# Soft MoE: transposing the exponentials by DMA in place of TensorE

### Which function is being tuned?

```
logits   = einsum('bnd,des->bnes', x_n, mu_n)
dispatch = softmax(logits, axis=1)                    # over tokens
combine  = softmax(logits.reshape(B, N, E*S), axis=-1)  # over slots
slot_in  = einsum('bnd,bnes->besd', x_ln, dispatch)
h        = gelu(einsum('besd,edh->besh', slot_in, W1) + b1)
slot_out = einsum('besh,ehd->besd', h, W2) + b2
out      = einsum('bsd,bns->bnd', slot_out.reshape(B, E*S, D), combine)
```

### Which lines change?

All 64 tile transposes of a batch become DMAs from SyncE, from SBUF to SBUF, each one 128x128 tile of f16 (32 KB), each adding 16 to one semaphore. They start when the piece of the exponentials is there and, from the second batch on, when the `mix` of the batch before has ended. TensorE's transposes, the copies of VectorE and ScalarE and their semaphores go. `mix` waits for all 64 DMAs of its batch ahead of its first group; the next batch's exponentials wait for the same count; `slots_out(b, 0)` now waits only for the banks' last reader.

```diff
+            for b in range(B):
+                if b:
+                    sp.wait_ge(s["mix"], 2 * b)
+                for q in range(NQ):
+                    sp.wait_ge(s["exp_lo"], NQ * b + q + 1)
+                    for e in range(4 * q, 4 * q + 4):
+                        for part in range(2):
+                            for j in range(2):
+                                sp.dma_start(expl_t[:, part, e, j * P:(j + 1) * P], expl_parts[:, part, j, e * P:(e + 1) * P], transpose=True).then_inc(s["et"], 16)
             for i in range(NT):
                 sp.wait_ge(x["acc"], NA * (i + 1))
...
-            def transposes(b, g):
-
-                q, j = g // 2, g % 2
-                pe.wait_ge(s["exp_lo"], NQ * b + q + 1)
-                if g >= 2:
-                    pe.wait_ge(s["et_act" if j else "et_dve"], NQ * b + q)
-                elif b:
-                    pe.wait_ge(s["so_dve"], NQ * b)
-                out = bank[2 + j].bitcast(F16)
-                for part in range(2):
-                    for n in range(4):
-                        t = pe.transpose(out[:, (4 * part + n) * P:(4 * part + n + 1) * P], expl_parts[:, part, j, (4 * q + n) * P:(4 * q + n + 1) * P], k.ident_half[:, :])
-                t.then_inc(s["et"], 1)
...
             def slots_out(b, q):
                 n0 = NQ * b + q
-                if q == 0:
-                    pe.wait_ge(s["et_dve"], NQ * (b + 1))
-                    pe.wait_ge(s["et_act"], NQ * (b + 1))
-                else:
+                if n0:
                     pe.wait_ge(s["so_dve"], n0)
...
             def mix(b, q):
                 pe.wait_ge(s["so_dve"], NQ * b + q + 1)
                 if q == 0:
+                    pe.wait_ge(s["et"], 16 * TILES * (b + 1))
                     pe.wait_ge(s["div"], NQ * (b + 1))
...
-            def copy_t(b, g):
-
-                q, j = g // 2, g % 2
-                if b:
-                    act.wait_ge(s["mix"], 2 * b)
-                act.wait_ge(s["et"], 2 * NQ * b + g + 1)
-                act.activation(expl_t[:, :, 4 * q:4 * q + 4, j * P:(j + 1) * P], bank[2 + j].bitcast(F16).rearrange("p (a e n) -> p a e n", a=2, e=4), ACT.Copy).then_inc(s["et_act"], 1)
...
             def exp_hi(b, q):
...
-                    act.wait_ge(s["et"], 2 * NQ * b)
+                    act.wait_ge(s["et"], 16 * TILES * b)
```

More of the change, by code:

```diff
@@ L1405, in phase_moe_experts @@
              ("load load_w load_b2 half ones beta seed seed_hi seed_in t stat var sd rstd shifted ident norm_d norm_a sq sqr l2 unit_t unit_hi unit_lo "
-              "log drained top max topc gt gr all below weight exp exp_hi exp_lo tok_hi tokw rowr rows et et_dve et_act "
+              "log drained top max topc gt gr all below weight exp exp_hi exp_lo tok_hi tokw rowr rows et "
               "slot in_dve in_act den den_out hid div gelu out so_act so_dve mix x3 dve").split()}
         PAIRS = ((0, 0), (0, 1), (1, 0))
+        TILES = 4 * E2
         block = ctx.enter_context(nc.Block())
@@ L1731, in _ @@
                 ahead(0)
-                transposes(b, 0)
-                transposes(b, 1)
                 conditioned(block_keys)
                 ahead(1)
-                transposes(b, 2)
-                transposes(b, 3)
                 slots_in(b, 1)
@@ L1742, in _ @@
                 ahead(2)
-                transposes(b, 4)
-                transposes(b, 5)
                 ahead(3)
-                transposes(b, 6)
-                transposes(b, 7)
                 slots_in(b, 2)
@@ L1926, in _ @@
                 in_(b, 0)
-                copy_t(b, 1)
-                copy_t(b, 3)
                 conditioned(key_squares)
@@ L1932, in _ @@
                 conditioned(row_exp)
-                if not more:
-                    copy_t(b, 5)
-                    copy_t(b, 7)
                 gelu(b, 0)
-                if more:
-                    copy_t(b, 5)
-                    copy_t(b, 7)
                 in_(b, 2)
@@ L2021, in row_scales @@
                 dve.tensor_scalar(row_inv[:, :], row_inv[:, :], 1.0 / (ESC * TSC), None, ALU.mult).then_inc(s["rows"], 1)
[L2023 to L2029, removed]
             def in_(b, q):
@@ L2255, in _ @@
                 ahead(0)
-                copy_t(b, 0)
                 ahead(1)
-                copy_t(b, 2)
                 conditioned(key_dot)
@@ L2265, in _ @@
                 ahead(2)
-                copy_t(b, 4)
                 ahead(3)
-                copy_t(b, 6)
                 conditioned(row_attn)
```

### What did one profiled run look like?

The page is one execution under the profiler, slowest core; times in us unless marked ns, Lnnn a source line. Parts: engine busy times, 40 slices in busy tenths (PEclk is TensorE's granted clock), DMA queues, the critical chain, the costliest instruction groups (busy, mean ns, idle before and its releaser), DMA issues. The chain is left out here.

```text
span 911.6 us, 31782 instructions
## 1 busy us (share of the span) xinstructions
PE 828.7 (91%) x13031; PEld 602.4 (66%) x13031; DVE 547.6 (60%) x2086; ACT 388.6 (43%) x1683; POOL 208.4 (23%) x397
## 2 busy tenths in 40 slices
PE   6677896769999999999999999986699999988998
PEld 4566554647878788887888888763366565766754
DVE  7999879645655444444444444447666656565587
ACT  5777567423333333333333333334445354544411
POOL 1000000395223666422222222236000000000100
PEclk9999899955555555555555555557799999989999
DMA  8600000000000000000000000003000000000000
GB/s 238 227 1 0 1 0 1 14 2 3 4 3 3 4 3 4 3 4 3 3 3 3 3 3 4 3 14 122 0 1 1 2 1 1 1 1 1 1 24 23
DMA packets 10443, 16.74 MB, mean 18 GB/s; under 512 B 2970, under 2 KB 8330, under 8 KB 9867
## 3 DMA queue, kind: packets, MB, share of 16 engines
q1 hardware_dynamic: 10152, 14.91, 5.1%
q10 hardware_dynamic: 162, 0.01, 0.0%
HBM read 13.87 MB, written 1.05 MB: 16 GB/s over the span
## 5 line engine op out<-in xcount | busy, mean ns | idle before, releaser
L1146 PEld LDWEIGHTS psum<-parts,w_hh_parts 128*128 128x128 f16 x8192 | 241.3, 104 | 90.2 <-DVE parts L1271 89.7
L1146 PE MATMUL psum<-parts,w_hh_parts 128*128 128x4 f16 (+1 forms) x8192 | 261.5, 168 | 3.7 <-DVE parts L1271 3.3
L1059 POOL TENSOR_SCALAR values<-hot,gated_parts 128x256 f16<-128x256 f16 x256 | 122.3, 479 | 246.9 <-DVE parts L1275 231.4
L1190 PE MATMUL psum<-values,hot 128*128 128x256 f16 x512 | 170.2, 436 | 7.0 <-POOL values L1059 7.0
L1210 ACT ACTIVATE r_gate<-psum 128x8 f32<-128x8 f32 x256 | 46.3, 181 | 248.9 <-PE psum L1146 248.9
L1268 DVE TENSOR_TENSOR_SCAN n_in<-r_gate,psum 128x24 f32<-128x24 f32 x256 | 52.2, 204 | 141.2 <-ACT r_gate L1210 141.0
L1271 DVE TENSOR_TENSOR_SCAN parts<-k_gate,steps 128x24 f16<-128x24 f32 x256 | 55.3, 216 | 82.4 <-ACT steps L1217 82.4
L1116 PE MATMUL psum<-w,w_ih_parts 128*128 128x64 f16 x576 | 90.2, 321 | 0.0
L1190 PEld LDWEIGHTS psum<-values,hot 128*128 128x128 f16 x512 | 75.6, 181 | 7.1 <-issue 7.1
L362 PE MATMUL psum<-hit,ones_bf 128*128 128x64 bf16 x1024 | 49.0, 200 | 18.0 <-DVE hit L477 17.9
L1215 ACT ACTIVATE k_gate<-psum 128x8 f32<-128x8 f32 x256 | 46.1, 180 | 37.4 <-PE psum L1146 0.2
(11 more groups left out here) (340 smaller groups left out, 1270.5 us busy)
## 6 DMA issues: line engine op xcount, KB each, us to landing
w<-in_w_dram SPq DMA_DIRECT2D x2, 1024.0 KB, 11.2
mu_unit<-in_mu_dram SPq DMA_DIRECT2D x1, 2048.0 KB, 19.0
bw<-in_bw_dram SPq DMA_DIRECT2D x2, 1024.0 KB, 20.3
moe_w<-in_moe_w_dram SPq DMA_DIRECT2D x2, 1024.0 KB, 6.2
x_tok<-in_x_dram SPq DMA_DIRECT2D x4, 256.0 KB, 3.6
x_chan<-in_x_chan_dram SPq DMA_DIRECT2D x1, 1024.0 KB, 8.3
out_dram<-junk SPq DMA_DIRECT2D x8, 128.0 KB, 1.7
w_ih<-in_w_ih_dram SPq DMA_DIRECT2D x1, 768.0 KB, 5.9
```

The lines of the kernel that those rows point to most:

```text
L1059: pool.tensor_scalar(values[:, pair % RING, part, :], k.hot[:, 1, n, :], gated_parts[:, part, n, e:e + 1], 0.0, ALU.mult, ALU.add).then_in ...
L1146: return pe.matmul(out, w, state, start=False, stop=last, skip_group_check=True)
L1190: p = pe.matmul(bank[4 + c][:, 0:D], k.hot[:, 0, n, c * P:(c + 1) * P], values[:, pair % RING, part, :], start=(n == 0 and part == 0), sto ...
```

### How long did it take before?

| what | before |
|---|---|
| median of 3 runs (lowest to highest) | 917.87 us (913.4 to 919.16) |
| the profiled execution's own time | 913.54 us |
| its span | 911.6 us |
| PE busy | 828.7 us, 91% |
| PEld busy | 602.4 us, 66% |
| DVE busy | 547.6 us, 60% |
| ACT busy | 388.6 us, 43% |
| granted TensorE clock, mean over the span | 0.74 |
| result store, 128 KB, from issue to landing (median) | 1.7 us |

### What happened to the run time?

Slower: a run takes 20.5% more time than it did.

The changed kernel takes 1103.86 us (median of 4 runs, lowest 1103.74) against 915.63 us (4 runs of the kernel before): a ratio of 1.2054, 95% interval 1.1988 to 1.212. It is slower by about 188 us. One of the four runs took 1153.57 us, at a mean granted clock of 0.614 where the other three had 0.693, and the ratio is that of the other three.

The account below looks back on a forecast made before the run. The prediction took TensorE to bound the Soft MoE batches; 113 us for streams outlasting their window and some 15 us for a lower clock, on top of the kernel before, gave about 1045 us, range 940 to 1240 us.

Parts of the forecast that it names:

- streams that do not fit: Soft MoE batches: 64 DMAs and a landing take about 66 us against 37.7, 28 us more per batch, 113 us in all.
- a price of 1.0 us per DMA: Transposing DMA stream: 1.0 us each, an estimate between one and two passes of 0.59 us.
- TensorE bounds these batches: Soft MoE batches: the chain runs along TensorE nearly without a break, about 50 us per batch.
- The forecast gain of 16 to 25 us for the dropped transposes: Soft MoE batches: 4.22 us of transposes and 2.27 us of waits go, some 4 to 6 us gained per batch.
- The window: From one mix's end to the next mix: 37.7 us, about 32 us once TensorE is quicker, for 64 DMAs.
- the clock term: Soft MoE batches: some 15 us for TensorE coming back at a lower clock after each wait.
- 73 ns per packet and 8 packets per engine: DMA queue: packet time from the plain queue, giving 0.59 us for a tile of 128 rows of 256 bytes.
- serial issue on SyncE: DMA stream: named, beside reading and writing apart, as a reason to take 1.0 us per DMA.
- The forecast's other side: DMA stream: at 0.45 us each, 64 take 29 us and fit, about 898 us; faster by over 1% had chance 0.16.

### Why was the prediction right in direction and range, and what it mis-sized?

The kernel became slower because SyncE, which sends the DMAs, issues 64 transposing DMAs per batch one after the other at 1.275 us each, 81.6 us in a batch that had taken 50.2 us, and the `mix` on TensorE waits for the last of them. Per batch the sum closes: before, 37.7 us lay between the end of one mix and the start of the next; after, it is 83.8 us (64 issues and 2.4 us to landing). The mix itself takes 13.9 us where it took 12.4, since TensorE starts it at a lower clock. That is 47.5 us more in a batch. The last mix starts at 840.53 us in the kernel before and at 1027.53 us after:

```profile
840.53 5.35 PE psum L1618 x48
```

```profile
1027.53 7.83 PE psum L1612 x48
```

So over the four batches it starts 187.0 us later, and what follows its start takes 3.5 us longer (74.6 against 71.1), which makes the 190.5 us between the two spans.

The forecast was 1045 us, made up of 113 us for streams that do not fit, from a price of 1.0 us per DMA, and some 15 us for a lower clock.

Point by point:

- That TensorE bounds these batches and the copies of VectorE and ScalarE lie beside the chain: held. With the tiles sent four to a DMA, which takes the same work from the three engines, the kernel took 898.48 us against 914.89. The forecast gain of 16 to 25 us for the dropped transposes came out at 16.4 us, at its lower end: the second batch went from 50.2 to 45.9 us.
- That the stream must fit between one mix and the next, and that what does not fit is paid four times: held. The window was read as 37.7 us, so that half a microsecond per DMA is hidden. With 16, 32 and 64 DMAs per batch for the same bytes the kernel took 898.48, 942.32 and 1103.86 us. When each quarter of the mix waited only for its own 16 DMAs the kernel took 1061.02 us (one run), 43 us less, by putting three quarters of the mix beside the stream.
- The price of one DMA, taken as 1.0 us: the step that was mis-sized. It measured 1.275 us, and 64 x 4 x 0.275 is 70 us. This more than covers the 59 us by which the forecast of 1045 us fell short of 1104. Of the 12 us between, the clock term further down accounts for 6, and another 4 go because the kernel before spent 54.5 us in its last batch (786.00 to 840.53) and not 50.2.
- The way to that price was also wrong. It was worked out from 73 ns per packet and 8 packets per engine, as work of the DMA engines, 0.59 us. They were busy 12% of the stream's time: 0.12 x 1.275 is 0.15 us per DMA. The page's queue row (packets, MB, share of 16 engines' span) gives the same as an estimate: against 10152 packets and 5.1% of 911.6 us before, each of the 256 DMAs added 160 packets, 10 per engine, of about 15 ns each.

```profile
q1 hardware_dynamic: 51112, 23.33, 7.7%
```

- The price sat on the issuing sequencer, nearly the same for 128, 256 and 512 columns (1.232, 1.247 and 1.267 us). The "serial issue on SyncE" that the prediction named beside it was the whole of it, and it was given no number of its own. That 1.0 us, a value between one and two passes of packets, came as near to 1.275 us as it did was luck: nothing it was worked out from sets the price.
- Some 15 us for a lower clock after the waits: too much. The rows show 1.4, 2.1 and 2.2 us more in the first three mixes and 3.5 us from the start of the last one on, 9 us in all. In the first batch the granted clock is 0.50, the lower of its two levels (1.2 GHz), while TensorE is idle, 0.55 in the first 4 us of the mix and 1.00, the upper level (2.4 GHz), in the next 4. This miss and that of the price have opposite signs.
- The forecast's other side, 898 us if the DMAs overlap at 0.45 us each and the stream is hidden: did not occur in this kernel, but that is the time that hidden streams gave (898.48 us). It took fewer DMAs, not faster ones.

The prediction could have asked which dimension a cost goes with: packets, bytes or instructions. The trace of the kernel before has rows for SyncE's own time. Its first nine single loads hold SyncE 0.43 to 5.18 us each, its result stores 0.33 us. By 0.43 us 64 DMAs take 28 us and just fit, by 0.5 us they take 32 us and nearly fill the window, which is 33.4 us once TensorE no longer transposes (698.00 to 731.38 us in the kernel with four tiles per DMA). With 64 plain copies in place of the transposing ones, each holding SyncE 0.60 us, the kernel took 942.04 us (one run), 24 us more than before. No row of that trace prices a transposing DMA.

The Trainium skill, in "DMA: Bandwidth & Descriptors", section "Rules for kernel authors", says to coalesce many small transfers and that under 64 KB one pays mostly overhead. The runs agree: 32 KB cost 1.232 us on SyncE and 128 KB 1.267 us, and with 16 DMAs in place of 64 for the same transposes the kernel took 898.48 us in place of 1103.86.

Open: what the sequencer does in the second 0.63 us of a transposing issue (1.275 us from issue to issue, 1.98 times the 0.645 us of a plain copy), and why a plain copy of 32 KB inside SBUF holds it 0.60 us when a store of 128 KB to DRAM holds it 0.33 us. No run took these apart. Transposes wider than 512 columns were not tried.

### What carries over to other kernels?

Count DMAs before bytes: multiply the number of issues in a stage by the issuing engine's time for one, and compare it with the window between the last reader of the old data and the first reader of the new. If the stream does not fit, make each DMA wider before giving the idea up; here the same transposes in a quarter of the DMAs turned a kernel 20% slower into one 1.8% faster (ratio 0.9818, 0.9779 to 0.9857), and that is nearly all that there was to gain. And if a consumer works in groups, let each group wait for its own part.

### What did the runs show of the hardware that was not expected?

- A transposing DMA of f16 from SBUF to SBUF holds SyncE 1.232, 1.247 and 1.267 us for 128, 256 and 512 columns of 128 partitions; issue to landing is 2.4 to 2.5 us in all three. The first of a stream, with nothing queued ahead of it, already holds SyncE 1.09 us.
- The DMA engines' share rises with the width: while a stream runs it is 0.12 with one tile per DMA and 0.51 with four. At 0.51 TensorE was busy without a break, and the kernel was no slower for it (899.33 us with the wide stream in one batch, 898.48 with it in four).
- A plain copy of the same 32 KB tile inside SBUF holds SyncE 0.60 us, nearly twice a store of four times the bytes to DRAM (0.33 us). It lands 1.8 us after its issue starts, a transposing one 2.4 us: the 0.6 us between them is the 0.63 us more on SyncE.
